# Cross attention's score product on TensorE: from fp32 to three fp32r products of high and low parts

## The chip, the cores and the metric

The kernel runs on one core of one Trainium2 chip. The metric is the device time of one execution in microseconds (us), as the median of several runs.

## The reference, cut to what matters

One decoder layer over 4 sequences of 512 rows of width 256, all in float32. Three blocks follow one another, each ending in a residual sum and a layer norm: self attention (4 heads), cross attention (16 heads of width 64 over a context of 1024 rows), and a feed-forward block that holds a small causal attention and a mixture of experts. The change is in cross attention alone:

```
q = (layer_norm(latents) @ Wq)            # 16 heads of 64, 512 queries
k, v = split(layer_norm(context) @ Wkv)   # 16 heads of 64, 1024 keys
k = apply_rope(k, cos, sin)
attn = softmax(clip(q @ k.T * 64**-0.5, -11, 11))
out = (attn @ v) @ Wo + bo                # then x = layer_norm(x + out)
```

## The kernel before, in words

The program runs four stages one after the other: self attention, cross attention, the latent attention of the feed-forward block, the experts. Each stage has one instruction stream for each engine, and streams wait for one another on semaphores written out by hand.

Cross attention (`cross_attention`, from L607) goes batch by batch (4), and in a batch through 64 steps `u`. A step is one pair of heads `p = u // 8` and one chunk of 128 keys `c = u % 8`; I call the eight steps of a head pair a group, so the stage has 32 groups. What a step does:

- TensorE, `scores` (L811): for both heads of the pair, 128 keys against 512 queries, contraction 64. Head 0 lies in partitions 0 to 63 of `kT` and `qT`, head 1 in 64 to 127. The result is in one of two halves of `p_s`. Both operands are float32.
- ScalarE (L956 to L960): the exponential of 128x1024 scores into one of four buffers `ex`.
- VectorE, `chunk` (L1068): clips the exponentials (L1073), and adds them to `acc` (L1082, not for `c = 0`), from which the sums of the softmax are made later.
- TensorE, `values` (L822): adds `v` times the clipped exponentials to `p_o`.

TensorE does two steps at a time (`for u in range(0, NU, 2)`): `scores(u)`, `scores(u + 1)`, then `values` of the two steps before, then the background work of both steps. I call this a double step; there are 128. Background work (`background`, L771) prepares the next group through two banks of `p_bg`: in the double step of `c` = 0 and 1 it fills KT 1 of the own group (the rotated keys 512 to 1023 transposed) and KV 0 of the next, in the second KV 1 and KV 2, in the third KV 3 and Q, in the fourth KT 0 of the next group (keys 0 to 511). KV and Q are products of high and low parts in fp32r already (L768: six or twelve matmuls each), KT is four transposes (L808). ScalarE takes each bank out (`evacuate`, L889) behind the exponential of its step: to `kv` (L908), `qT` (L913) or `kT` (L915), and counts `bg_act`. A fill waits until the one two before it is out (L773 and L774); the scores of `c = 0` and `c = 4` wait for the evacuations of KT and Q (L814).

What else a group holds: on VectorE two rotations (`rotate`, two operations each, L988 and L989, behind `c` = 3 and 5; GpSimd adds the halves, L757 and L758), one `divide` of a finished head pair (L1002, behind `c = 6`) and one small reciprocal (L998, behind `c = 2`). On TensorE the `sums` of a pair (L840, behind the KT 0 of most groups). Some groups have more: near the end of a batch VectorE works out statistics (L1014, L1021) and normalises the next batch's context (L1032), TensorE transposes it (L792), and in the second group of a batch TensorE does the output projection of the batch before (`project_out`, L851), which VectorE adds (L1054). In the last batch VectorE adds the output bias `bo` (L1058), and takes and applies layer norm statistics (L116 to L120, L1065).

VectorE takes its work in the order of the loop at L1097: `chunk(b, u)`, then `divide`, `invert`, `rotate`, output sums, statistics. ScalarE's order is the loop at L954: exponential, head pair out, sums out, evacuations of this step.

Of the kernel before, what the change touches and what calls it, by code (L numbers as in the profile page):

```python
# [15 lines left out]
P = 128  # L16
# [163 lines left out]
def self_attention(nc, sems, X, ident, later, ctx_dram, w_kv, w_q, x_dram, ln_g, ln_b, q_g, k_g, wqT, wkT, wvT, woT, b_o):  # L180
    with ExitStack() as ctx:
# [272 lines left out]
        def _(dve):  # L454
# [133 lines left out]

XA_SEMS = ("dve_steps", "normed", "ln_normed", "xs_ready", "ls_ready", "bg_full", "bg_act", "rot_ready",
           "kr_ready", "pool_steps", "s_full", "exp_ready", "clipped", "y_added", "added",  # L590
           "sum_full", "sum_used", "inverted", "av_done", "c_high", "l_high", "o_out", "oT_ready", "y_full")
XA_DMA_SEMS = ("c_loaded", "cx_loaded", "sums_spread", "inverse_stored", "inverse_loaded")


class CrossWeights:
# [11 lines left out]
def cross_attention(nc, sems, X, ident, weights, ctx_dram, cos, sin, lat_g, lat_b, ctx_g, ctx_b, w_o, b_o):  # L607
    with ExitStack() as ctx:
# [2 lines left out]
        wo = sc.sb("wo", [P, XP, D])  # L611
        g_in = sc.sb("g_in", [P, 2, KD])
        b_in = sc.sb("b_in", [P, 2, KD])
        bo = sc.sb("bo", [P, D])
        c2 = sc.sb("c2", [P, CT, XD])
        s2 = sc.sb("s2", [P, CT, XD])
        ones = sc.sb("ones", [P, XD])
# [10 lines left out]
        t12 = sc.sb("t12", [P, 2, 4, 2, XD])  # L628
        t1, t2 = t12[:, 0, :, :, :], t12[:, 1, :, :, :]
        cT = sc.sb("cT", [P, KD, SC])  # L630
        kT = sc.sb("kT", [P, 2, SC])
        qT = sc.sb("qT", [P, 2, S])
        ex = sc.sb("ex", [P, 4, 2, S])
        acc = sc.sb("acc", [P, 2, 2, S])
        sm = sc.sb("sm", [P, S])
# [40 lines left out]

        order = [(0, f) for f in FIRST] + [x for b in range(B) for u in range(NU) for x in fills_at(b, u)]
        no = {x: n for n, x in enumerate(order)}

        SUMS_AT = {(p + 1) * PC + PC - 1: (0, p) for p in range(XP - 2)} | {LAST + 4: (0, XP - 2), 2: (-1, XP - 1)}  # L680
        COPY_AT = {(p + 2) * PC: (0, p) for p in range(XP - 2)} | {LAST + 5: (0, XP - 2), 3: (-1, XP - 1)}
# [18 lines left out]
        @block.sync  # L700
        def _(sp):
            with nc.allow_non_contiguous_dma("small vectors"):
                for n, (g, bb) in enumerate(((ctx_g, ctx_b), (lat_g, lat_b))):
                    sp.dma_start(g_in[:, n, :], g.rearrange("(k p) -> p k", p=P)).then_inc(m["c_loaded"], 16)
                    sp.dma_start(b_in[:, n, :], bb.rearrange("(k p) -> p k", p=P)).then_inc(m["c_loaded"], 16)
                for j in range(2):
                    sp.dma_start(c2[:, :, j * 32:(j + 1) * 32], cos.rearrange("(t p) d -> p t d", p=P)).then_inc(m["c_loaded"], 16)
                    sp.dma_start(s2[:, :, j * 32:(j + 1) * 32], sin.rearrange("(t p) d -> p t d", p=P)).then_inc(m["c_loaded"], 16)
            sp.dma_start(wo[:, :, :], w_o.rearrange("(k p) n -> p k n", p=P)).then_inc(m["c_loaded"], 16)
            sp.dma_start(bo[:, :], b_o.unsqueeze(0).broadcast_to([P, D])).then_inc(m["c_loaded"], 16)  # L710

            def context(b):
                sp.wait_ge(m["c_high"], UP + b)
                sp.dma_start(cx[:, :, :], ctx_dram[b].rearrange("(t p) d -> p t d", p=P)).then_inc(m["cx_loaded"], 16)

            def invert(b, k):

                n = b * XP + k
                sp.wait_ge(m["sum_used"], UP + n + 1)
                if n > 0:  # L720
                    sp.wait_ge(m["inverted"], UP + n)
                for j in range(2):
                    sp.dma_start(spread[j * XD:(j + 1) * XD, :], sm[j * XD:j * XD + 1, :].rearrange("o (p e) -> o p e", p=XD))\
                        .then_inc(m["sums_spread"], 16)
                sp.wait_ge(m["inverted"], UP + n + 1)
                if n > 0:
                    sp.wait_ge(m["inverse_loaded"], 32 * n)
                sp.dma_start(inv_dram.rearrange("j (p e) -> (j p) e", p=XD), inverse[:, :]).then_inc(m["inverse_stored"], 16)
                sp.wait_ge(m["inverse_stored"], 16 * (n + 1))
                sp.wait_ge(m["oT_ready"], UP + n)  # L730
                for j in range(2):
                    sp.dma_start(rcp[j * XD:(j + 1) * XD, :], inv_dram[j:j + 1, :].broadcast_to([XD, S])).then_inc(m["inverse_loaded"], 16)

            context(1)
            for b in range(B):
                if b > 0:
                    invert(b - 1, XP - 1)
                for k in range(XP - 3):
                    invert(b, k)
                if b + 2 < B:  # L740
                    context(b + 2)
                for k in range(XP - 3, XP - 1):
                    invert(b, k)
            sp.wait_ge(m["inverse_loaded"], 32 * (B * XP - 1))
            sp.wait_ge(m["cx_loaded"], 16 * (B - 1))
        C_LOADS = 16 * 10

        @block.gpsimd
        def _(pool):
# [11 lines left out]
        def _(pe):  # L761
# [9 lines left out]
            def background(b, f):  # L771
                n = no[b, f]
                if n >= 2:  # L773
                    pe.wait_ge(m["bg_act"], UP + n - 1)  # L774
                out = p_bg[:, n % 2, :]
                if f == ("T", 0):
                    pe.wait_ge(m["normed"], UP + b + 1)
                if f == ("T", 4):
                    pe.wait_ge(m["ln_normed"], UP + b + 1)
                if f == ("KV", 0, 0):  # L780
                    pe.wait_ge(m["xs_ready"], UP + b + 1)
                if f == ("Q", 0):
                    pe.wait_ge(m["ls_ready"], UP + b + 1)
                if f[0] == "T":
                    i = f[1]
                    for j in range(4):
                        if i < 4:
                            k, t = divmod(4 * i + j, CT)
                            src = cx[:, t, k * P:(k + 1) * P]
                        else:  # L790
                            src = ln[:, j, (i - 4) * P:(i - 3) * P]
                        last = nc.tensor.transpose(out[:, j * P:(j + 1) * P], src, ident[:, :])  # L792
                elif f[0] == "KV":
                    _, p, i = f
                    for j in range(2):
                        t = 2 * i + j
                        last = product(out[:, j * 2 * P:(j + 1) * 2 * P],
                                       [lambda k, x=x, t=t: x[:, k, t * P:(t + 1) * P] for x in (cT_hi, cT_lo)],
                                       [lambda k, w=w: w[:, k, p, :] for w in (wkv_hi, wkv_lo)], ((0, 0), (0, 1), (1, 0)))
                elif f[0] == "Q":  # L800
                    p = f[1]
                    last = product(out, [lambda k, i=i: wq[:, i, k, p * P:(p + 1) * P] for i in range(2)],
                                   [lambda k, x=x: x[:, k, :] for x in (lT_hi, lT_lo)], ((0, 0), (0, 1), (1, 0)))
                else:
                    _, p, q = f
                    pe.wait_ge(m["kr_ready"], UP + b * ROPES + 2 * p + q + 1)
                    for j in range(4):
                        last = nc.tensor.transpose(out[:, j * P:(j + 1) * P], kv[:, p % 2, 4 * q + j, 0:P], ident[:, :])  # L808
                last.then_inc(m["bg_full"], 1)

            def scores(b, u):  # L811
                p, c = divmod(u, PC)
                if c in (0, PC // 2):
                    pe.wait_ge(m["bg_act"], UP + max(no[b, ("KT", p, c // (PC // 2))], no[b, ("Q", p)]) + 1)  # L814
                pe.wait_ge(m["exp_ready"], UP + b * NU + u - 1)
                for j in range(2):
                    rows = slice(j * XD, (j + 1) * XD)
                    last = nc.tensor.matmul(p_s[:, u % 2, j, :], kT[rows, p % 2, c * P:(c + 1) * P], qT[rows, p % 2, :],  # L818
                                            start=True, stop=True)
                last.then_inc(m["s_full"], 1)  # L820

            def values(b, u):  # L822
# [63 lines left out]
        def _(act):  # L886
            act.wait_ge(m["c_loaded"], C_LOADS)

            def evacuate(b, f):  # L889
# [19 lines left out]
                else:  # L909
                    g = b * XP + f[1]  # L910
                    act.wait_ge(m["s_full"], UP + (g - 1) * PC)
                    if f[0] == "Q":
                        ins = nc.scalar.activation(qT[:, f[1] % 2, :], src, ACT.Copy)  # L913
                    else:
                        ins = nc.scalar.activation(kT[:, f[1] % 2, f[2] * S:(f[2] + 1) * S], src, ACT.Copy)  # L915
                ins.then_inc(m["bg_act"], 1)

            def context_high(b):
# [56 lines left out]
        def _(dve):  # L975
# [79 lines left out]

            def add_bias(t0, t1):
                dve.wait_ge(m["y_added"], UP + t1 // 2)
                ch.step(nc.vector.tensor_tensor(X[:, t0:t1, :], X[:, t0:t1, :], bo[:, :].unsqueeze(1).broadcast_to([P, t1 - t0, D]), ALU.add))  # L1058

            def out_stats(t0, t1):  # L1060
                layer_norm_stats(nc, ch, [X[:, t, :] for t in range(t0, t1)], st, mv, rstd, tmp, 1e-5)
# [6 lines left out]
            def chunk(b, u):  # L1068
# [6 lines left out]
                if c >= 1:  # L1075
# [5 lines left out]
                        first = acc[:, p % 2, :, :]  # L1081
                    nc.vector.tensor_tensor(acc[:, p % 2, :, :], first, e, ALU.add).then_inc(m["added"], 1)  # L1082

            ch.start(0)
            for n in range(3):
                stats(n, 0)
# [7 lines left out]
            latents_low(0)  # L1094
            rotate(0, 0)
            rotate(0, 1)
            for b in range(B):  # L1097
                for u in range(NU):
                    chunk(b, u)
                    for x in due(DIVIDE_AT, b, u):  # L1100
                        dve.wait_ge(m["inverse_loaded"], 32 * (x[0] * XP + x[1] + 1))
                        divide(*x)
# [1073 lines left out]
```

## Time and profile before

| what | us |
|---|---|
| median of 3 runs | 1979.8 (1969.56 to 1985.31) |
| profiled execution, own time | 1973.89 |
| its span, first to last instruction | 1972.1 |
| mean granted TensorE clock | 0.913 |
| cross attention's steps | from 320.6 to about 1193 |

The profile is of one execution, 0.3% under the median; times in the rows are counted from the span's first instruction. TensorE's rows are split in PE (matmuls) and PEld (weight loads). A float32 matmul of the program is two matmul instructions of the trace, an fp32r one is a single instruction; the trace writes f32 for both.

### The profile page before, as it was taken

The numbers are of one execution on the slowest core, as the hardware profiler recorded it, in microseconds if no ns is written. First come the engines' busy times: TensorE is split into PE (matmuls) and PEld (weight loads), VectorE is DVE, ScalarE is ACT, GpSimd is POOL, SyncE is SP. The second block draws the span as 40 slices with busy tenths as digits, with TensorE's granted clock in tenths as the row PEclk, the third lists the DMA queues.
The fourth block names the chain that finished last, engine by engine and source line by source line (L and its number), as shares of the span: only waits on it lengthen the run. The fifth ranks groups of instructions, "written<-read, shape, count | busy, mean of one in ns | idle before, by whom it ended". The sixth has DMA issues, their size and how long they took to land. (4 is left out here: it accounts for less than half of the span.)

```text
span 1972.1 us, 25541 instructions
## 1 busy us (share of the span) xinstructions
PE 1588.0 (81%) x8522; PEld 951.8 (48%) x8522; DVE 1177.4 (60%) x2236; ACT 858.1 (44%) x1497; POOL 267.9 (14%) x230
## 2 busy tenths in 40 slices
PE   3688847999999999999999985587777867319991
PEld 2455425555455444554465433364545555306771
DVE  5544475778757877578756875766655564601114
ACT  1455514455535454355535531264645554203332
POOL 3100001211122112121112110100000000152220
PEclk9998868999999999999999987698988999559996
DMA  3100001000100010000000001500000000621214
GB/s 112 40 1 1 1 8 49 6 12 12 33 6 12 12 33 12 6 12 12 12 6 12 12 7 61 116 1 1 0 0 0 0 1 1 219 97 60 65 60 138
DMA packets 63243, 61.56 MB, mean 31 GB/s; under 512 B 20544, under 2 KB 54336, under 8 KB 62880
## 3 DMA queue, kind: packets, MB, share of 16 engines
q1 hardware_dynamic: 59728, 50.83, 8.9%
q0 software_dynamic: 3408, 9.34, 1.3%
q8 instruction: 62, 1.02, 0.2%
q14 instruction: 45, 0.37, 0.1%
HBM read 41.21 MB, written 18.81 MB: 30 GB/s over the span
## 5 line engine op out<-in xcount | busy, mean ns | idle before, releaser
L1073 DVE TENSOR_SCALAR xa_ex<-xa_ex 128x1024 f32<-128x1024 f32 x256 | 183.4, 716 | 181.0 <-ACT xa_ex L960 179.5
L960 ACT ACTIVATE xa_ex<-xa_p_s 128x1024 f32<-128x1024 f32 x256 | 261.1, 1023 | 45.1 <-PE xa_p_s L818 44.8
L818 PE MATMUL xa_p_s<-xa_qT,xa_kT 64*128 64x512 f32 x1024 | 255.9, 617 | 10.2 <-ACT xa_kT L915 5.7
L829 PE MATMUL xa_p_o<-xa_ex,xa_kv 128*64 128x512 f32 x1024 | 252.8, 612 | 13.8 <-DVE xa_ex L1073 13.8
L1082 DVE TENSOR_TENSOR xa_acc<-xa_acc,xa_ex 128x1024 f32<-128x1024 f32 x192 | 256.1, 1334 | 6.6
L908 ACT ACTIVATE xa_kv<-xa_p_bg 128x512 f32<-128x512 f32 x128 | 77.1, 602 | 230.7 <-PE xa_p_bg L768 230.6
L1546 ACT ACTIVATE la_prob<-la_p_s,la_nmx 128x512 f32<-128x512 f32 (+3 forms) x256 | 126.2, 532 | 108.3 <-DVE la_nmx L1682 106.3
L757 POOL TENSOR_TENSOR xa_kv<-xa_t 128x256 f32<-128x256 f32 x64 | 67.2, 1050 | 725.6 <-DVE xa_t L989 725.6
L1682 DVE TENSOR_REDUCE la_nmx<-la_p_s 128x1 f32<-128x512 f32 (+3 forms) x256 | 114.6, 485 | 77.3 <-PE la_p_s L1404 76.7
L829 PEld LDWEIGHTS xa_p_o<-xa_ex,xa_kv 128*64 128x64 f32 x1024 | 61.7, 137 | 188.1 <-issue 149.0
L818 PEld LDWEIGHTS xa_p_s<-xa_qT,xa_kT 64*128 64x128 f32 x1024 | 87.0, 185 | 116.9 <-issue 58.8
L1415 PE MATMUL la_p_tp<-ident,la_prob 128*128 128x128 f32 x640 | 110.3, 291 | 25.0 <-DVE la_big L1669 6.9
L768 PE MATMUL xa_p_bg<-xw_wkv_hi,xa_cT_hi 128*128 128x256 f32 x512 | 113.4, 303 | 7.7 <-ACT xa_cT L902 4.1
L768 PEld LDWEIGHTS xa_p_bg<-xw_wkv_hi,xa_cT_hi 128*128 128x128 f32 x512 | 78.8, 191 | 63.0 <-issue 50.3
L2094 DVE COPY me_hT<-me_p_ht 128x512 f32<-128x512 f32 x39 | 27.0, 692 | 133.2 <-PE me_p_ht L1937 133.2
L1403 PE MATMUL la_p_s<-la_kT,la_qT 128*128 128x512 f32 (+3 forms) x256 | 97.5, 418 | 7.2 <-DVE X L1713 5.0
L768 PE MATMUL xa_p_bg<-xw_wkv_lo,xa_cT_hi 128*128 128x256 f32 x512 | 102.5, 281 | 0.0
L768 PE MATMUL xa_p_bg<-xw_wkv_hi,xa_cT_lo 128*128 128x256 f32 x512 | 102.3, 281 | 0.0
L915 ACT ACTIVATE xa_kT<-xa_p_bg 128x512 f32<-128x512 f32 x64 | 38.3, 598 | 143.4 <-PE xa_p_bg L808 143.4
L758 POOL TENSOR_TENSOR xa_kv<-xa_t 128x256 f32<-128x256 f32 x64 | 93.9, 1467 | 0.0
L1415 PEld LDWEIGHTS la_p_tp<-ident,la_prob 128*128 128x128 f32 x640 | 71.5, 148 | 35.2 <-DVE la_big L1669 7.6
L768 PEld LDWEIGHTS xa_p_bg<-xw_wkv_lo,xa_cT_hi 128*128 128x128 f32 x512 | 78.9, 189 | 0.0
(305 smaller groups left out, 2734.9 us busy)
## 6 DMA issues: line engine op xcount, KB each, us to landing
xa_rcp<-xa_inverse_rows SPq DMA_DIRECT2D x62, 128.0 KB, 2.8
rows<-la_blank SPq DMA_DIRECT2D x39, 129.0 KB, 6.3
me_xt<-rows SPq DMA_DIRECT2D x39, 129.0 KB, 2.1
xw_cx<-in_ctx SPq DMA_DIRECT2D x4, 1024.0 KB, 5.4
me_w1s<-in_L_ffn_w SPq DMA_DIRECT2D x8, 512.0 KB, 10.7
me_w2s<-in_L_ffn_w SPq DMA_DIRECT2D x8, 512.0 KB, 10.5
me_w1s<-routed SPq DMA_DIRECT2D x8, 512.0 KB, 8.0
xw_cx<-in_L_xattn_Wkv SPq DMA_DIRECT2D x4, 512.0 KB, 5.4
```

Of the source, the lines that this page charges most:

```text
L758: nc.gpsimd.tensor_tensor(kr[:, :, :, 32:64], t1[:, :, :, 32:64], t2[:, :, :, 0:32], ALU.add).then_inc(m["kr_ready"], 1)
L768: last = nc.tensor.matmul(out, xx(k), ww(k), start=(n == 0), stop=(n == len(steps) - 1))
L818: last = nc.tensor.matmul(p_s[:, u % 2, j, :], kT[rows, p % 2, c * P:(c + 1) * P], qT[rows, p % 2, :], start=True, stop=True)
L829: last = nc.tensor.matmul(p_o[j * XD:(j + 1) * XD, :], kv[:, p % 2, c, P + j * XD:P + (j + 1) * XD], ex[:, u % 4, j, :], start=(c == 0), s ...
L908: ins = nc.scalar.activation(kv[:, p % 2, 2 * i:2 * i + 2, :], src.rearrange("p (t n) -> p t n", t=2), ACT.Copy)
L960: nc.scalar.activation(ex[:, u % 4, :, :], p_s[:, u % 2, :, :], ACT.Exp, scale=XD ** -0.5).then_inc(m["exp_ready"], 1)
L1073: nc.vector.tensor_scalar(e, e, LO, HI, ALU.max, ALU.min).then_inc(m["clipped"], 1)
L1082: nc.vector.tensor_tensor(acc[:, p % 2, :, :], first, e, ALU.add).then_inc(m["added"], 1)
L1403: nc.tensor.matmul(p_s[:, bank, c0:c0 + nk], qT[:, h, i * P:(i + 1) * P], kT[:, h // 2, 0:nk], start=True, stop=False)
L1415: last = nc.tensor.transpose(bank[:, col:col + P], prob[:, h % NB_P, FIRST[i] + j * P:FIRST[i] + (j + 1) * P], ident[:, :])
L1546: last = nc.scalar.activation(prob[:, s % NB_P, FIRST[i]:FIRST[i] + nk], p_s[:, BANK[more][("S", s, n)], c0:c0 + nk], ACT.Exp, bias=nmx[:, ...
L1682: last = nc.vector.tensor_reduce(nmx[:, s, i:i + 1], p_s[:, BANK[more][("S", s, n)], c0:c0 + nk], AX.X, ALU.max, negate=True)
```

## The change

`kT` and `qT` become two tiles each, a high part (rounded to fp32r by ScalarE's copy out of the bank) and a low part (the bank minus the high part, a new VectorE operation). Scores become three products: high by high, high by low, low by high, summed in `p_s`. For each product both heads are issued one behind the other, each in its 64 rows. The low parts are taken by a new function `low`, which VectorE calls right behind `chunk` in the step of the fill, ahead of `divide`, `invert` and `rotate`. The scores of `c = 0` and `c = 4` now wait for the low parts, and so does a fill whose bank held a Q or KT two fills before. The output bias `bo` has no tile of its own any more: SP loads it into the context's buffer in the last batch.

```
+        split = [x for x in order if x[1][0] in ("Q", "KT")]
+        split_no = {x: n for n, x in enumerate(split)}
...
-            sp.dma_start(bo[:, :], b_o.unsqueeze(0).broadcast_to([P, D])).then_inc(m["c_loaded"], 16)
...
             for b in range(B):
+                if b == B - 1:
+                    sp.wait_ge(m["c_high"], UP + B)
+                    sp.dma_start(bo, b_o.unsqueeze(0).broadcast_to([P, D])).then_inc(m["bias_loaded"], 16)
...
                 if n >= 2:
                     pe.wait_ge(m["bg_act"], UP + n - 1)
+                    if order[n - 2] in split_no:
+                        pe.wait_ge(m["bg_low"], UP + split_no[order[n - 2]] + 1)
...
                 if c in (0, PC // 2):
-                    pe.wait_ge(m["bg_act"], UP + max(no[b, ("KT", p, c // (PC // 2))], no[b, ("Q", p)]) + 1)
+                    pe.wait_ge(m["bg_low"], UP + max(split_no[b, ("KT", p, c // (PC // 2))], split_no[b, ("Q", p)]) + 1)
                 pe.wait_ge(m["exp_ready"], UP + b * NU + u - 1)
-                for j in range(2):
-                    rows = slice(j * XD, (j + 1) * XD)
-                    last = nc.tensor.matmul(p_s[:, u % 2, j, :], kT[rows, p % 2, c * P:(c + 1) * P], qT[rows, p % 2, :],
-                                            start=True, stop=True)
+                for n, (k, q) in enumerate(((kT_hi, qT_hi), (kT_hi, qT_lo), (kT_lo, qT_hi))):
+                    for j in range(2):
+                        rows = slice(j * XD, (j + 1) * XD)
+                        last = nc.tensor.matmul(p_s[:, u % 2, j, :], k[rows, p % 2, c * P:(c + 1) * P], q[rows, p % 2, :],
+                                                start=(n == 0), stop=(n == 2))
...
+            def low(b, f):
+
+                n = no[b, f]
+                g = b * XP + f[1]
+                dve.wait_ge(m["bg_act"], UP + n + 1)
+                dve.wait_ge(m["s_full"], UP + (g - 1) * PC)
+                if f[0] == "Q":
+                    high, out = qT_hi[:, f[1] % 2, :], qT_lo[:, f[1] % 2, :]
+                else:
+                    part = slice(f[2] * S, (f[2] + 1) * S)
+                    high, out = kT_hi[:, f[1] % 2, part], kT_lo[:, f[1] % 2, part]
+                nc.vector.tensor_tensor(out, p_bg[:, n % 2, :], as32(high), ALU.subtract).then_inc(m["bg_low"], 1)
...
             rotate(0, 0)
             rotate(0, 1)
+            low(0, ("Q", 0))
+            low(0, ("KT", 0, 0))
             for b in range(B):
                 for u in range(NU):
                     chunk(b, u)
+                    for x in fills_at(b, u):
+                        if x in split_no:
+                            low(*x)
                     for x in due(DIVIDE_AT, b, u):
```

## Rows read from the trace of the kernel before

**Rows 1.** The page: TensorE's busy share; granted clock in 40 slices, in tenths.
```profile
PE 1588.0 (81%) x8522; PEld 951.8 (48%) x8522; DVE 1177.4 (60%) x2236; ACT 858.1 (44%) x1497; POOL 267.9 (14%) x230
...
PEclk9998868999999999999999987698988999559996
```

**Rows 2.** Busy time by stretch: us, each engine's busy (x), PEclk, DMA, GB/s.
```profile
320.00:1188.00 868.00, 840.51 (x4344) 437.61 (x4346) 631.60 (x891) 420.10 (x561) 157.15 (x126) 0.99 0.04 13
...
615.95:640.73 24.78, 24.78 (x133) 12.53 (x131) 18.23 (x22) 12.61 (x18) 5.58 (x5) 1.00 0.04 13
```

**Rows 3.** Timeline of TensorE in a plain group: start, us, line, names, count.
```profile
634.32 0.63 PE L768 MATMUL xa_p_bg<-xa_lT_lo,xw_wq 128*128 128x512 f32 x2
634.78 0.63 PE L768 MATMUL xa_p_bg<-xa_lT_hi,xw_wq 128*128 128x512 f32 x2
635.34 1.99 PE L818 MATMUL xa_p_s<-xa_qT,xa_kT 64*128 64x512 f32 x8
637.26 1.94 PE L829 MATMUL xa_p_o<-xa_ex,xa_kv 128*64 128x512 f32 x8
639.13 0.66 PE L808 MATMUL xa_p_bg<-ident,xa_kv 128*128 128x128 f32 x4
639.72 1.08 PE L840 MATMUL xa_p_sum<-xa_acc,xa_ones 128*64 128x512 f32 x4
640.73 1.99 PE L818 MATMUL xa_p_s<-xa_qT,xa_kT 64*128 64x512 f32 x8
```

**Rows 4.** Timeline of TensorE's weight loads within one double step of scores.
```profile
707.21 0.19 PEld L818 LDWEIGHTS xa_p_s<-xa_qT,xa_kT 64*128 64x128 f32 x2 [0.24 <-issue]
...
707.64 0.19 PEld L818 LDWEIGHTS xa_p_s<-xa_qT,xa_kT 64*128 64x128 f32 x2 [0.23 <-issue]
```

**Rows 5.** Timeline of VectorE in the last double step of the plain group.
```profile
635.60 0.69 DVE L1073 TENSOR_SCALAR xa_ex<-xa_ex 128x1024 f32<-128x1024 f32 x1 [1.37 <-ACT xa_ex L960]
...
637.47 0.68 DVE L988 TENSOR_TENSOR xa_t<-xa_kv,xa_c 128x512 f32<-128x512 f32 x1
638.07 0.69 DVE L989 TENSOR_TENSOR xa_t<-xa_kv,xa_s 128x512 f32<-128x512 f32 x1
...
639.39 1.63 DVE L1082 TENSOR_TENSOR xa_acc<-xa_acc,xa_ex 128x1024 f32<-128x1024 f32 x1
640.94 1.21 DVE L1002 TENSOR_TENSOR xa_oT<-xa_oT,xa_rcp 128x512 f32<-128x512 f32 x1
...
646.82 0.69 DVE L1073 TENSOR_SCALAR xa_ex<-xa_ex 128x1024 f32<-128x1024 f32 x1 [2.20 <-ACT xa_ex L960]
```

**Rows 6.** Groups of VectorE instructions by form: count, busy, mean ns.
```profile
L1054 DVE TENSOR_TENSOR X<-xa_p_sum,X 128x512 f32<-128x512 f32 x6 | 4.2, 692 | 46.1 <-PE xa_p_sum L851 46.1
```

**Rows 7.** Timeline of ScalarE in the same double step and the next.
```profile
635.45 0.60 ACT L913 ACTIVATE xa_qT<-xa_p_bg 128x512 f32<-128x512 f32 x1
...
639.82 0.60 ACT L915 ACTIVATE xa_kT<-xa_p_bg 128x512 f32<-128x512 f32 x1 [2.28 <-PE xa_p_bg L808]
...
645.21 0.60 ACT L915 ACTIVATE xa_kT<-xa_p_bg 128x512 f32<-128x512 f32 x1 [1.79 <-PE xa_p_bg L808]
```

**Rows 8.** Timeline of TensorE at other ends of groups, with idle time before.
```profile
343.28 2.05 PE L818 MATMUL xa_p_s<-xa_qT,xa_kT 64*128 64x512 f32 x8 [0.69 <-ACT xa_kT L915]
...
442.43 1.99 PE L818 MATMUL xa_p_s<-xa_qT,xa_kT 64*128 64x512 f32 x8
...
499.65 1.13 PE L818 MATMUL xa_p_s<-xa_qT,xa_kT 64*128 64x512 f32 x4 [1.33 <-ACT xa_ex L960]
...
1136.82 3.44 PE L829 MATMUL xa_p_o<-xa_ex,xa_kv 128*64 128x512 f32 x8 [3.81 <-DVE xa_ex L1073]
```

**Rows 9.** Timeline of VectorE at the end of the fifth group.
```profile
443.76 0.69 DVE L1002 TENSOR_TENSOR xa_oT<-xa_oT,xa_rcp 128x512 f32<-128x512 f32 x1
```

**Rows 10.** Busy time by stretch, around two of these idle times (columns as in 2).
```profile
1136.80:1140.30 3.50, 3.48 (x9) 0.70 (x10) 3.46 (x4) 0.00 (x0) 0.00 (x0) 0.58 0.02 5
...
497.20:505.50 8.30, 6.27 (x34) 2.96 (x32) 6.51 (x9) 5.80 (x7) 0.16 (x1) 1.00 0.40 127
```

More of the change, by code:

```diff
@@ L590 @@
            "kr_ready", "pool_steps", "s_full", "exp_ready", "clipped", "y_added", "added",
-           "sum_full", "sum_used", "inverted", "av_done", "c_high", "l_high", "o_out", "oT_ready", "y_full")
-XA_DMA_SEMS = ("c_loaded", "cx_loaded", "sums_spread", "inverse_stored", "inverse_loaded")
+           "sum_full", "sum_used", "inverted", "av_done", "bg_low", "c_high", "l_high", "o_out", "oT_ready", "y_full")
+XA_DMA_SEMS = ("c_loaded", "cx_loaded", "bias_loaded", "sums_spread", "inverse_stored", "inverse_loaded")
 class CrossWeights:
@@ L613, in cross_attention @@
         b_in = sc.sb("b_in", [P, 2, KD])
-        bo = sc.sb("bo", [P, D])
+        bo = cx[:, 0, :]
         c2 = sc.sb("c2", [P, CT, XD])
@@ L630, in cross_attention @@
         cT = sc.sb("cT", [P, KD, SC])
-        kT = sc.sb("kT", [P, 2, SC])
-        qT = sc.sb("qT", [P, 2, S])
+        kT_hi = sc.sb("kT_hi", [P, 2, SC], F32R)
+        kT_lo = sc.sb("kT_lo", [P, 2, SC], F32R)
+        qT_hi = sc.sb("qT_hi", [P, 2, S], F32R)
+        qT_lo = sc.sb("qT_lo", [P, 2, S], F32R)
         ex = sc.sb("ex", [P, 4, 2, S])
@@ L745, in _ @@
             sp.wait_ge(m["cx_loaded"], 16 * (B - 1))
-        C_LOADS = 16 * 10
+        C_LOADS = 16 * 9
         @block.gpsimd
@@ L912, in evacuate @@
                     if f[0] == "Q":
-                        ins = nc.scalar.activation(qT[:, f[1] % 2, :], src, ACT.Copy)
+                        ins = nc.scalar.activation(qT_hi[:, f[1] % 2, :], src, ACT.Copy)
                     else:
-                        ins = nc.scalar.activation(kT[:, f[1] % 2, f[2] * S:(f[2] + 1) * S], src, ACT.Copy)
+                        ins = nc.scalar.activation(kT_hi[:, f[1] % 2, f[2] * S:(f[2] + 1) * S], src, ACT.Copy)
                 ins.then_inc(m["bg_act"], 1)
@@ L1057, in add_bias @@
                 dve.wait_ge(m["y_added"], UP + t1 // 2)
-                ch.step(nc.vector.tensor_tensor(X[:, t0:t1, :], X[:, t0:t1, :], bo[:, :].unsqueeze(1).broadcast_to([P, t1 - t0, D]), ALU.add))
+                dve.wait_ge(m["bias_loaded"], 16)
+                ch.step(nc.vector.tensor_tensor(X[:, t0:t1, :], X[:, t0:t1, :], bo.unsqueeze(1).broadcast_to([P, t1 - t0, D]), ALU.add))
             def out_stats(t0, t1):
```

## The prediction

> **What bounds the kernel now.** I read the page first, then the busy time by stretch, then the timelines of one group engine by engine. The page shows TensorE busy for 81% of the span at a clock near full in the middle slices [rows 1]. The stretch of cross attention's steps says why: of 868 us TensorE is busy 840.5, VectorE 631.6, ScalarE 420.1, at a granted clock of 0.99, the higher of the two levels, 2.4 GHz; in a plain group (24.78 us) TensorE is busy all the time and VectorE 18.2 us [rows 2]. The reader is to see that a group lasts as long as TensorE's own work, and that VectorE has about 6.5 us free in it. The timeline then shows the four kinds of work without a gap: from scores to values 1.92 us (635.34 to 637.26), values 1.87, KT 0 and sums 1.60, and the next group's scores at 640.73 [rows 3].
>
> What matters as much is where that next score stands against VectorE. KT 0 is evacuated from 639.82 to 640.42 [rows 7], behind the sums of TensorE, so today the scores at 640.73 wait for nothing. VectorE at that moment is still adding step 6 (639.39, 1.63 us) and begins its divide only at 640.94 [rows 5].
>
> **Scores on TensorE.** Now one pass over both heads takes 0.43 us (707.21 to 707.64; the two loads of each pass start together, so the halves run side by side) [rows 4]. A double step is four passes, 1.72 of the 1.92 us; 0.20 is the first load and the turn to the next kind of work, and stays. After, a double step is six passes of 512 columns in fp32r. The trace has fp32r at 512 columns only over the whole array: two in 0.46 us (634.32 to 634.78), 0.23 each [rows 3]. It has no fp32r in half the rows. From below a pass is half of the fp32 pass, 0.215 us; from above the two heads run one behind the other, 0.46 us. I take 0.23, the row with the same type and columns, because fp32 in halves shows that halves run side by side. Then 6 x 0.23 = 1.38: **a double step gains 0.34 us**; all 128 would gain 43.5 us. What is late next where this gain is real is again TensorE, so it counts in full there.
>
> The Trainium skill ("TensorE: Matmul & The Clock Gate", section "Back-to-back issue gap") puts a warm stream at N/2.4 + 2.5 ns, 216 ns for 512 columns. The row shows 230 for fp32r. By the page the sum below would be 87 x 6 x 0.014 = 7 us lower, by the row it is as it stands.
>
> **Low parts on VectorE.** 96 new operations (32 Q, 64 KT), each 128x512, one operand in PSUM. The nearest row is L1054, the same shape with PSUM: 0.69 us; the next one starts 0.60 behind such an operation [rows 5, 6]. From below nothing; from above 1.21, what the divide takes at 640.94 while GpSimd's rotation runs [rows 5]. I take 0.69. Three a group are 2.1 us, which the free 6.5 us would hold; so by busy time alone they cost nothing. But a position decides, not the sum:
>
> - KT 1: VectorE sits idle for 2.20 us before 646.82, and ScalarE's copy is out at 645.81 [rows 5, 7]. The low part fits; values of that step come a double step later. Cost 0. A fill that now waits for this low part comes a double step later too. Cost 0.
> - Q: the copy ends at 636.05 [rows 7], VectorE reaches it behind the add, where the rotation stands now (637.47). It moves everything behind it by 0.60.
> - KT 0: **the scores of the next group wait for it**, and it comes in VectorE's order behind clip and add of step 6, in the place of the divide. So it starts at 640.94 + 0.60 = 641.54, ends 0.69 later, and with 0.05 for the semaphore scores start at 642.28 instead of 640.73: **1.55 us late**. The start of this chain, the clip at 635.60, hangs on ScalarE and through it on TensorE's KV 3, so it keeps its distance to the double step. TensorE alone would be ready at 640.73 - 0.34; it idles 1.9 us, and the gain of that double step is lost.
>
> Behind the waiting scores the values of steps 6 and 7 queue on TensorE, and ScalarE waits for them; behind the low part on VectorE the divide and the clip of step 7 are 1.3 us later, but values of step 7 come some 2.5 us behind the late scores and find it done.
>
> **A plain group** is then 3 x -0.34 + 1.55 = +0.5 us: the change loses more at the group's end than it gains in the rest.
>
> **The 31 ends of groups,** by the same rule (start of what stands behind the add of step 6, plus 1.34, minus the start of the scores; the rows of the first and the fifth group stand for the others, which are read in the same way):
> - 11 plain ones: 11 x 1.55 = 17.1.
> - 4 at a batch's first group, where no sums cover the copy (scores already wait 0.69, at 343.28 [rows 8]): 1.8 each, 7.2.
> - 3 behind an output projection: 0.6 each, 1.9.
> - 3 in the fifth group, with four statistics more on VectorE: 443.76 + 1.34 - 442.43 = 2.7 [rows 8, 9], but the next double step no longer waits for VectorE and gives 1.7 back: 3.0 together.
> - 3 in the sixth (normalising): 3.2, 1.4 back: 5.4. 3 in the seventh: 0.85, all given back. 3 at a batch's end: 0.5 each, 1.6. One in the last batch, where VectorE normalises 12 tiles: 7.3, 6.9 back: 0.4.
> - The start of the stage: 0.9.
>
> Together +37.5. The double steps that keep their gain are 128 less 31 at ends and 10 counted above: 87 x 0.34 = 29.6. **Net +8 us.** Two costs come on top. In the fifth and sixth groups VectorE is nearly full, and a low part more there I put at 2 us in all. And at their six ends TensorE would idle about 3 us: after 3.81 us idle the values took 3.44 instead of 1.94, at a clock of 0.58; after 1.33 us the clock stayed 1.00 [rows 3, 8, 10]. 1.5 us for four of six is 6. **Sum +16 us.**
>
> Other parts cost nothing: the bias is one 128 KB load less at the start and one at the start of the last batch, behind a semaphore long raised, so SP's inversions queued behind it are held by one issue, and steps 0 to 40 lie between it and its use; the copies out of the banks keep their shape. If that cover were gone, it would be some 3 us once.
>
> The profiled execution took 1973.9, so 1990 on its terms; the median shown is 0.3% above it, and on that it is **1996 us, +0.8%**. A measurement of this kernel tells about 1% from no change.
>
> **Rivals.**
> 1. *The halves don't run side by side in fp32r* (the change doesn't do what it says). Six passes become twelve, 0.46 per product: +1.04 a double step. 87 x 1.04 + 37.5 + 10 x 1.38 = +142, **2122 us**. For it: no row of fp32r in half the rows, and 0.43 us for 512 columns at 2.4 GHz are two cycles a column where 0.23 is about one, so each half would need twice the feed. Against: fp32 halves are side by side to a few ns. 12%.
> 2. *The clock falls at every end of a group,* as idle times grow to 1.9 us and more. For it: 3.81 us did it; against: 1.33 us did not [rows 10]. 25 more ends x 1.5 = 38 on top of 16: **2034 us**. 12%.
> 3. *The low part is ready in time.* This is the side of a gain: VectorE would have to begin KT 0's low part before 639.65 in the time of the rows, 1.9 us earlier than I work out; then all 128 double steps keep 0.34 and only the start costs: -43, **1937 us**. For it: VectorE has 6.5 us free in a group, 1.37 of it just ahead of this chain [rows 5]. Against: that wait is for an exponential behind KV 3, and the order on the engine is fixed. 18%, with cases half way.
>
> **How the numbers follow.** The forecast's case holds 58%. Its own range is 1980 to 2020: passes of 0.215 take 8 us off, low parts slowed as the divide is add 0.5 for each of some 20 ends, 10 us, and the clock at six ends is 0 to 9. Of it 40 lie within 1%, 18 above. Faster is rival 3 without its mildest part, 16; within 1% is 40 + 2; slower is 18 + 12 + 12 = 42. The range for 8 in 10 takes in rival 2 and most half-way cases of rival 3, and leaves rival 1 out: 1945 to 2050.
>
> **What would show it.** L818 with 1536 matmuls in place of 1024; passes of both heads starting together every 0.23 us (rival 1: every 0.23 us a single one). In the waits, scores held by the new VectorE subtraction some 31 times for 1.9 us or more, a row that does not exist now. Plain groups of 25.2 to 25.4 us, their first three double steps 0.34 shorter, the last longer by about 1.55. VectorE busy 66 us more in the stage. Granted clock at plain ends near 1.00 (rival 2: 0.6). Plain groups under 24 us with no wait for the subtraction would make the forecast wrong (rival 3).

## The result and the profile after

The changed kernel takes **2039.64 us** (median of 4 runs, 2026.58 to 2041.5) beside 1982.53 for the kernel before: ratio **1.0287 [1.0223, 1.0351]**, 2.9% slower. The forecast was 1996 us, +0.8%: the sign and the late scores are there, the size is off by more than a factor of three. The time lies next to rival 2 (2034 us), which had 12%. It is inside the range of 1945 to 2050 only because that range took in rival 2; the range of the forecast's own case, 1980 to 2020, it misses.

The page of the kernel after, beside [rows 1]: busy share of TensorE, granted clock in 40 slices, and the groups of the scores (busy us, mean ns | idle before, and what ended it).

```profile
PE 1589.9 (78%) x9034; PEld 1017.7 (50%) x9034; DVE 1227.9 (60%) x2332; ACT 854.6 (42%) x1497; POOL 270.5 (13%) x230
...
PEclk9998859999999999998999989688897989559996
...
L827 PE MATMUL xa_p_s<-xa_qT_hi,xa_kT_hi 64*128 64x512 f32 x512 | 119.7, 464 | 72.5 <-DVE xa_kT_lo L1105 70.8
...
L827 PE MATMUL xa_p_s<-xa_qT_hi,xa_kT_lo 64*128 64x512 f32 x512 | 107.4, 415 | 0.0
L827 PE MATMUL xa_p_s<-xa_qT_lo,xa_kT_hi 64*128 64x512 f32 x512 | 106.5, 412 | 0.0
```

There are 1536 matmuls in three products, and in front of the first kind 70.8 us of idle time on TensorE, ended by the new subtraction on VectorE. The waits of TensorE (us in total, times, longest) say how often:

```profile
PE xa_p_s L827 <- DVE xa_kT_lo L1105: 70.8, 32, 6.4
```

Thirty-two times: once a group, the start of the stage included. The timeline of TensorE shows one such end of a plain group, where [rows 3] show it before, then three other places of the same kernel.

```profile
390.61 0.51 PE L827 MATMUL xa_p_s<-xa_qT_hi,xa_kT_hi 64*128 64x512 f32 x2
390.95 0.40 PE L827 MATMUL xa_p_s<-xa_qT_lo,xa_kT_hi 64*128 64x512 f32 x2
391.19 0.40 PE L827 MATMUL xa_p_s<-xa_qT_hi,xa_kT_lo 64*128 64x512 f32 x2
...
392.21 1.94 PE L838 MATMUL xa_p_o<-xa_ex,xa_kv 128*64 128x512 f32 x8
394.08 0.66 PE L816 MATMUL xa_p_bg<-ident,xa_kv 128*128 128x128 f32 x4
394.67 1.08 PE L849 MATMUL xa_p_sum<-xa_acc,xa_ones 128*64 128x512 f32 x4
397.55 0.50 PE L827 MATMUL xa_p_s<-xa_qT_hi,xa_kT_hi 64*128 64x512 f32 x2 [1.80 <-DVE xa_kT_lo L1105]
397.88 0.39 PE L827 MATMUL xa_p_s<-xa_qT_lo,xa_kT_hi 64*128 64x512 f32 x2
...
398.92 0.63 PE L827 MATMUL xa_p_s<-xa_qT_lo,xa_kT_hi 64*128 64x512 f32 x2
...
399.91 2.73 PE L838 MATMUL xa_p_o<-xa_ex,xa_kv 128*64 128x512 f32 x8
...
544.29 0.63 PE L816 MATMUL xa_p_bg<-ident,xa_kv 128*128 128x128 f32 x4 [1.20 <-POOL xa_kv L764]
...
1130.44 0.50 PE L827 MATMUL xa_p_s<-xa_qT_hi,xa_kT_hi 64*128 64x512 f32 x2 [1.82 <-DVE xa_kT_lo L1105]
...
1222.44 0.50 PE L827 MATMUL xa_p_s<-xa_qT_hi,xa_kT_hi 64*128 64x512 f32 x2 [1.80 <-DVE xa_kT_lo L1105]
```

Read from the top: "x2" is the pair of heads, which starts together, and a pair follows every 0.23 to 0.24 us once the first is under way. From the first score to the first value it now takes 1.60 us where it took 1.92. Then the idle time of 1.80 us, as the forecast had it. What it had not is below: the passes behind the idle time grow from 0.39 to 0.63 us, and eight matmuls of values take 2.73 us in place of 1.94. VectorE in the same stretch, beside [rows 5]:

```profile
390.86 0.69 DVE L1083 TENSOR_SCALAR xa_ex<-xa_ex 128x1024 f32<-128x1024 f32 x1 [1.05 <-ACT xa_ex L969]
...
392.73 0.68 DVE L1105 TENSOR_TENSOR xa_qT_lo<-xa_p_bg,xa_qT_hi 128x512 fp32r<-128x512 f32 x1
...
394.54 0.69 DVE L1083 TENSOR_SCALAR xa_ex<-xa_ex 128x1024 f32<-128x1024 f32 x1
395.25 1.64 DVE L1092 TENSOR_TENSOR xa_acc<-xa_acc,xa_ex 128x1024 f32<-128x1024 f32 x1
396.81 0.68 DVE L1105 TENSOR_TENSOR xa_kT_lo<-xa_p_bg,xa_kT_hi 128x512 fp32r<-128x512 f32 x1
397.41 0.67 DVE L1011 TENSOR_TENSOR xa_oT<-xa_oT,xa_rcp 128x512 f32<-128x512 f32 x1
398.01 0.68 DVE L1083 TENSOR_SCALAR xa_ex<-xa_ex 128x1024 f32<-128x1024 f32 x1
```

KT 0's low part stands in the divide's old place, 5.95 us behind the clip at 390.86 (before: 5.34), and ends at 397.49, 0.06 ahead of the scores. The stretches (us, busy of TensorE, weight loads, VectorE, ScalarE, GpSimd, then PEclk, DMA, GB/s) show the clock of that end, and then the three stages from the first scores on:

```profile
390.60:395.50 4.90, 4.90 (x29) 2.15 (x28) 4.57 (x7) 2.47 (x5) 0.80 (x1) 1.00 0.00 0
395.60:397.50 1.90, 0.15 (x2) 0.00 (x0) 1.90 (x3) 0.69 (x1) 1.87 (x2) 1.00 0.00 0
397.50:401.50 4.00, 3.95 (x16) 1.97 (x18) 3.02 (x4) 1.51 (x2) 0.00 (x0) 0.58 0.00 0
401.50:404.60 3.10, 3.10 (x24) 2.03 (x20) 0.64 (x1) 1.33 (x2) 0.00 (x0) 0.99 0.02 1
320.60:1277.90 957.30, 852.59 (x4942) 509.99 (x4942) 703.89 (x1052) 419.23 (x562) 158.85 (x126) 0.95 0.05 13
1277.90:1738.00 460.10, 338.86 (x2280) 236.77 (x2280) 272.79 (x559) 223.57 (x474) 11.19 (x8) 0.86 0.07 16
1738.00:2039.00 301.00, 187.09 (x803) 135.39 (x802) 81.51 (x307) 83.38 (x198) 72.46 (x79) 0.77 0.32 105
```

The same two stretches of the kernel before:

```profile
320.60:1229.70 909.10, 862.81 (x4430) 452.81 (x4430) 653.95 (x958) 421.94 (x562) 157.04 (x127) 0.98 0.05 14
1229.70:1675.90 446.20, 331.85 (x2280) 232.17 (x2280) 273.53 (x559) 224.23 (x474) 11.19 (x8) 0.89 0.07 16
```

The granted clock is 1.00 up to the idle time and 0.58 in the mean of the 4 us behind it, so at the lower of its two levels (1.2 GHz, 0.5) for most of them; then it is back. A plain group (the one from 370.66 to 397.55) takes 26.9 us: its double steps are 7.01, 6.48, 6.47 and 6.93, where 5.79, 6.81, 6.79 and 5.38 stood before.

**Where the time went.** The profiled executions differ by 67.1 us (2040.98 to 1973.89). Cross attention, from its first scores to the next stage, takes 957.3 where it took 909.1: **+48.2**. What follows takes 761.3 where it took 742.4, +18.9, at a lower granted clock (latent attention 0.86, before 0.89), though none of its code changed. In the profiles of the ten kernels below this rest lies anywhere from 742 to 763 us, and with only the bias moved it is 748.5. It is not mere scatter between executions: the first kernel below has the stage as short as before (908.7) and is still 0.64% slower in its median, clear of noise, with a rest of 762.7 us at a clock of 0.82 where the kernel before has 742.4 at 0.85. What sets the clock of the later stages is not shown. The medians differ by 57.1 us, so some 9 of them lie there unexplained; what follows explains the 48.2. Below, "stage" is always this length of cross attention in a kernel's profiled execution.

### The profile page after: what moved, and what is told of

Read it like the earlier page. It is cut to its first block and busy times, and to the rows that moved or that the text cites. A ratio compares the mean times of both kernels' runs of the same rounds, so it can differ in the third digit from the quotient of the medians.

```text
span 2039.2 us, 26790 instructions
## 1 busy us (share of the span) xinstructions
PE 1589.9 (78%) x9034; PEld 1017.7 (50%) x9034; DVE 1227.9 (60%) x2332; ACT 854.6 (42%) x1497; POOL 270.5 (13%) x230
## 3 DMA queue, kind: packets, MB, share of 16 engines
q8 instruction: 66, 1.08, 0.2%
## 5 line engine op out<-in xcount | busy, mean ns | idle before, releaser
L838 PE MATMUL xa_p_o<-xa_ex,xa_kv 128*64 128x512 f32 x1024 | 271.7, 655 | 5.8 <-DVE xa_ex L1083 5.8
L827 PE MATMUL xa_p_s<-xa_qT_hi,xa_kT_hi 64*128 64x512 f32 x512 | 119.7, 464 | 72.5 <-DVE xa_kT_lo L1105 70.8
L838 PEld LDWEIGHTS xa_p_o<-xa_ex,xa_kv 128*64 128x64 f32 x1024 | 66.5, 147 | 142.6 <-issue 119.2
L827 PEld LDWEIGHTS xa_p_s<-xa_qT_hi,xa_kT_hi 64*128 64x128 f32 x512 | 50.1, 192 | 126.0 <-DVE xa_kT_lo L1105 93.9
L827 PE MATMUL xa_p_s<-xa_qT_hi,xa_kT_lo 64*128 64x512 f32 x512 | 107.4, 415 | 0.0
L827 PE MATMUL xa_p_s<-xa_qT_lo,xa_kT_hi 64*128 64x512 f32 x512 | 106.5, 412 | 0.0
L924 ACT ACTIVATE xa_kT_hi<-xa_p_bg 128x512 fp32r<-128x512 f32 x64 | 38.2, 597 | 155.6 <-PE xa_p_bg L816 155.6
```

Of the source, the lines that this page charges most:

```text
L827: last = nc.tensor.matmul(p_s[:, u % 2, j, :], k[rows, p % 2, c * P:(c + 1) * P], q[rows, p % 2, :], start=(n == 0), stop=(n == 2))
L838: last = nc.tensor.matmul(p_o[j * XD:(j + 1) * XD, :], kv[:, p % 2, c, P + j * XD:P + (j + 1) * XD], ex[:, u % 4, j, :], start=(c == 0), s ...
```

## The experiments

All edits are on the changed kernel unless said. Ratios are to the kernel before, run on the same chip.

**The wait alone.** Scores take the high parts three times, so that they need no low part and wait only for ScalarE's copies, as before; the subtractions stay. Each of the three starts anew, so one product of high parts is left. (The product lacks its low parts.)

```
-  pe.wait_ge(m["bg_low"], UP + max(split_no[...KT...], split_no[...Q...]) + 1)
+  pe.wait_ge(m["bg_act"], UP + max(no[...KT...], no[...Q...]) + 1)
-  for n, (k, q) in enumerate(((kT_hi, qT_hi), (kT_hi, qT_lo), (kT_lo, qT_hi))):
+  for n, (k, q) in enumerate(((kT_hi, qT_hi), (kT_hi, qT_hi), (kT_hi, qT_hi))):
```

> This kernel multiplies the high parts three times (the last product stays, so the low parts are left out of the scores) and lets the scores wait for the copies again; the 96 subtractions on VectorE and the 1536 matmuls stay. Theory (the wait for KT 0's low part is the cost): no scores late at group ends, no fall of the clock, each of the 128 double steps of scores 0.34 us shorter than before, plain groups of 23.4 us instead of 24.8: 43 us under the kernel before, about 1940 us. Rival (the subtractions load VectorE, or the fp32r passes themselves are dear): still over 1982 us, most likely near the 2040 us of the changed kernel.

Measured: 1990.96 us, 1.0064 [1.0039, 1.009], stage 908.7. The wait with all that hangs on it is worth 957.3 - 908.7 = 48.6 us. But the gain that should then have appeared did not: I had expected some 50 us less. TensorE's timeline of this kernel shows where it stuck, at the start of a plain group and behind the end of a fifth:

```profile
392.13 1.08 PE L838 MATMUL xa_p_o<-xa_ex,xa_kv 128*64 128x512 f32 x4
393.62 1.08 PE L838 MATMUL xa_p_o<-xa_ex,xa_kv 128*64 128x512 f32 x4 [0.41 <-DVE xa_ex L1083]
...
444.61 1.87 PE L838 MATMUL xa_p_o<-xa_ex,xa_kv 128*64 128x512 f32 x4 [3.22 <-DVE xa_ex L1083]
```

Scores come in time, but the values of step 7 now wait for their clip, which stands behind the low part and the divide on VectorE: 0.41 us in a plain group, 3.22 where VectorE has statistics to do, and there the four values behind it take 1.87 us where they take 1.08 elsewhere. In all, TensorE's values wait 34.3 us for clips here and 13.8 in the kernel before. So the subtractions have a second price, apart from the wait.

**That second price.** As in the experiment just shown, and without any subtraction; fills no longer wait for one either. (Low parts are neither taken nor used.)

```
-  if order[n - 2] in split_no:
-      pe.wait_ge(m["bg_low"], ...)
...
-  low(0, ("Q", 0))
-  low(0, ("KT", 0, 0))
...
-  for x in fills_at(b, u):
-      if x in split_no:
-          low(*x)
```

> Three fp32r products of the high parts (the last one stays; low parts are left out), scores wait for the copies, and no subtraction on VectorE at all: the TensorE part of the change alone. Theory (without the subtractions only the 0.34 us a double step remain): cross attention 40 to 43 us shorter than before, about 1938 us, and some 40 us less than the kernel that keeps the subtractions without the wait, so that their load alone eats the gain. Rival (the gain is lost elsewhere on TensorE or ScalarE, for example in the first double step of a group): within 10 us of that kernel, 1980 us or more.

Measured: 1956.35 us, 0.9868 [0.9844, 0.9891], stage 882.2. Against the experiment before, the subtractions on VectorE cost 908.7 - 882.2 = **26.5 us** even when TensorE never waits for one (no such row is left in its waits). And the passes alone bring 909.1 - 882.2 = **26.9 us**, not 43: the plain group falls to 23.46 us, as 4 x 0.33 says, but in groups where VectorE is nearly full TensorE's gain turns into a wait. TensorE behind a fifth group's end, and then the whole sixth group by stretch:

```profile
442.20 1.08 PE L836 MATMUL xa_p_o<-xa_ex,xa_kv 128*64 128x512 f32 x4 [2.03 <-DVE xa_ex L1081]
```

```profile
437.50:463.40 25.90, 23.87 (x148) 13.73 (x146) 24.71 (x60) 12.50 (x18) 2.54 (x4) 1.00 0.04 11
```

VectorE is busy 24.71 of 25.90 us there, against 18.11 of 23.40 in a plain group of this kernel: there the bound has moved to VectorE.

**The clock behind the idle time.** 16 spare transposes into a free bank stand ahead of the late scores and wait for their bank as a fill does; nothing else changes.

```
+  if c == 0 and (b > 0 or u > 0):
...
+      for j in range(16):
+          nc.tensor.transpose(p_bg[:, n % 2, ...], ident[:, :], ident[:, :])
```

> The changed kernel, with 16 spare transposes on TensorE (about 1.75 us) ahead of the scores that wait for KT 0's low part, into a bank that the next fill overwrites. Theory (the clock falls because TensorE idles 1.8 us at the group's end): scores start as late as in the changed kernel, last double step still 6.9 us, but the double step behind it takes 5.45 instead of 7.05 us at a granted clock of 1.00; 23 ends x 1.6 = 36 us less than the changed kernel, about 2004 us. Rival (the slow double step has another cause: the subtraction of KT 1, the turn to fp32r): it stays at 7.05 us and the time at 2040 or above.

Measured: 2011.87 us, 1.0175 [1.0128, 1.0222], stage 929.7. TensorE's timeline and the stretch of the double step behind the end:

```profile
392.45 1.97 PE L827 MATMUL xa_p_bg<-ident 128*128 128x128 f32 x16
394.34 0.51 PE L834 MATMUL xa_p_s<-xa_qT_hi,xa_kT_hi 64*128 64x512 f32 x2
...
395.94 1.94 PE L845 MATMUL xa_p_o<-xa_ex,xa_kv 128*64 128x512 f32 x8
...
399.81 0.50 PE L834 MATMUL xa_p_s<-xa_qT_hi,xa_kT_hi 64*128 64x512 f32 x2
```

```profile
394.30:399.80 5.50, 5.50 (x38) 3.43 (x36) 3.61 (x5) 2.81 (x4) 0.00 (x0) 1.00 0.02 4
```

The scores are as late as before (last double step 6.96), but the next double step takes 5.47 us in place of 7.03, at a clock of 1.00, and does the same work. With more work on TensorE the stage is 957.3 - 929.7 = **27.6 us** shorter: that is the clock's part, less what the transposes cost by themselves. The first double steps behind the 20 ends at which the changed kernel's clock fell are 32.4 us shorter together (hardly any of it from the one in the last batch, where 4.59 us stay idle and the clock falls here too); but behind the output projections the last double step grows from 5.98 to 6.95 us, three times. Four spare transposes in place of sixteen:

> As the kernel with 16 spare transposes, but with 4, which leaves about 1.35 us idle ahead of the late scores instead of 1.80. Theory (the length of the idle time decides over the clock): the clock stays at 1.00 behind plain ends, their first double step 5.47 us, cross attention within 3 us of the 929.7 us with 16 transposes. Rival (any gap ahead of fp32r passes lowers the clock): first double steps of 7 us and cross attention at 957 us as in the changed kernel.

Measured: 2010.31 us (2 runs), 1.0178 [1.0105, 1.0251], stage 931.7. The idle time at plain ends falls only to 1.23 us, and the double step behind is 5.45 there too; at the end of each batch's first group it stayed long (2.4 us idle) and the clock still fell. But behind longer idle times, 3.17 to 3.22 us where the sixth groups end, it held all three times; TensorE at one of them, and its stretch:

```profile
475.58 0.50 PE L834 MATMUL xa_p_s<-xa_qT_hi,xa_kT_hi 64*128 64x512 f32 x2 [3.17 <-DVE xa_kT_lo L1112]
```

```profile
475.60:479.60 4.00, 4.00 (x25) 2.08 (x26) 3.60 (x6) 1.51 (x2) 0.00 (x0) 1.00 0.01 1
```

**Is it fp32r?** The changed kernel with its subtractions and its wait, but with one fp32 score product, as before, on the high parts. (Low parts are taken and waited for, and not used.)

```
-  for n, (k, q) in enumerate(((kT_hi, qT_hi), (kT_hi, qT_lo), (kT_lo, qT_hi))): ...
+  last = nc.tensor.matmul(p_s[:, u % 2, j, :], as32(kT_hi[rows, ...]), as32(qT_hi[rows, ...]),
                           start=True, stop=True)
```

> The changed kernel with scores as one fp32 product of the high parts, as the kernel before has it (the low parts are taken and waited for, and left out of the product). Theory (place and wait of KT 0's subtraction make the loss): double steps of scores as long as before, the last one of a plain group 6.93 us as in the changed kernel, 31 ends worth +37 us, 2016 us, if the clock holds at idle times of 1.55 us; if it falls there as it does behind 1.8 us, another 30 to 40, 2050 us. Rival (the fp32r passes, with half as many cycles a column, are what draws the clock down or costs the time): near the kernel before, under 1995 us.

Measured: 2039.16 us, 1.0284 [1.0249, 1.0319], stage 960.1. At plain ends the clock held (first double step 5.79), which the expectation put at 2016 us, yet the time is nearer to the 2050 that it gave for a fallen clock: the late ends cost 960.1 - 909.1 = 51.0 us without a fall of the clock at plain ends, where my sum had 37.5 + 2 + 6 = 45.5 for the same things. (At five other ends, behind 2.59 to 6.05 us, the clock fell.) That fp32 kept its clock at plain ends could be the type of the passes or the shorter idle time, 1.49 us. So once more with the subtraction behind the divide:

```
-  for x in fills_at(b, u): ... low(*x)      # ahead of divide
   for x in due(DIVIDE_AT, b, u): divide(*x)
+  for x in fills_at(b, u): ... low(*x)      # behind it
```

> The fp32 kernel with the wait, with the low parts taken behind the divide instead of ahead of it: the idle time at plain ends grows from 1.5 to about 2.1 us (to 2.6 where the divide is slowed by GpSimd). Theory (the length decides, whatever the type): the clock falls behind these ends in fp32 too, the first double step takes 7.3 to 7.9 us instead of 5.79, the last 7.5 to 8.1 instead of 6.94; 20 to 23 ends of about 2.5 us more, cross attention 1005 to 1020 us instead of 960. Rival (the fp32r passes draw the clock down): the first double step stays at 5.79 us, cross attention 975 to 985 us.

Measured: 2077.82 us (2 runs), 1.052 [1.0378, 1.0662], stage 993.3, between the two answers. TensorE's timeline at five ends:

```profile
376.59 1.99 PE L826 MATMUL xa_p_s<-xa_qT_hi,xa_kT_hi 64*128 64x512 f32 x8 [1.49 <-DVE xa_kT_lo L1104]
...
404.04 2.93 PE L826 MATMUL xa_p_s<-xa_qT_hi,xa_kT_hi 64*128 64x512 f32 x6 [2.61 <-DVE xa_kT_lo L1104]
...
651.77 2.82 PE L826 MATMUL xa_p_s<-xa_qT_hi,xa_kT_hi 64*128 64x512 f32 x8 [2.61 <-DVE xa_kT_lo L1104]
...
680.87 1.56 PE L826 MATMUL xa_p_s<-xa_qT_hi,xa_kT_hi 64*128 64x512 f32 x6 [2.61 <-DVE xa_kT_lo L1104]
...
708.91 1.56 PE L826 MATMUL xa_p_s<-xa_qT_hi,xa_kT_hi 64*128 64x512 f32 x6 [3.20 <-DVE xa_kT_lo L1104]
```

Six fp32 matmuls take 2.93 us behind an idle time of 2.61 and 1.56 behind one of the same length. So the clock falls under fp32 as well, and it doesn't take fp32r passes; whether they make a fall more likely is not shown. But the same idle time lowers the clock at one end and not at another: even 3.20 us did not at 708.91, nor 3.17 us under fp32r above, where 1.80 did in the changed kernel. The length of the idle time alone doesn't say which; that stays open.

**Where the subtraction stands.** Between clip and add of its step, in place of behind the add:

```
   nc.vector.tensor_scalar(e, e, LO, HI, ALU.max, ALU.min).then_inc(m["clipped"], 1)
+  for x in fills_at(b, u):
+      if x in split_no: low(*x)
   dve.wait_ge(m["clipped"], UP + b * NU + u + 1)
```

> The changed kernel with the subtraction called between the clip and the add of its step instead of behind both. Theory (VectorE's order sets when the scores start): KT 0's low part begins when ScalarE's copy is out, scores of the next group start 5.5 us after those of the last double step instead of 6.94, TensorE idles about 0.5 us and the clock stays at 1.00. Plain groups of about 23.9 us; the total 20 to 30 us under the kernel before, 1953 to 1963 us. Rival (VectorE's load, not its order, is the cost): no change from 2040 us.

Measured: 1979.83 us, 0.9988 [0.996, 1.0016], stage 903.9. One move takes 53 us off the stage. TensorE's timeline at a plain end:

```profile
392.67 0.50 PE L827 MATMUL xa_p_s<-xa_qT_hi,xa_kT_hi 64*128 64x512 f32 x2 [0.41 <-DVE xa_kT_lo L1108]
```

0.41 us idle in place of 1.80, and plain groups of 24.0 us. It is some 20 us short of what I had expected. Most of that lies in groups that are now longer than before instead of shorter: the fifth and sixth take 25.4 and 27.6 us (24.8 and 26.1 before), with VectorE busy 21.9 and 26.8 of them, and the first group of each later batch 27.5 (25.8 before).

KT 0 filled ahead of the values on TensorE, and its low part taken ahead of step 6's clip (the other low parts stand between clip and add, as in the experiment just shown):

```
   scores(b, u + 1)
+  if u % PC == PC - 2:
+      for x in fills_at(b, u): background(*x)
...
+      if x in split_no and c != PC - 2: low(*x)     # between clip and add
...
+  for x in fills_at(b, u):
+      if x in split_no and u % PC == PC - 2: low(*x)
   chunk(b, u)
```

> The changed kernel with KT 0 filled ahead of the values in the last double step of a group, and its low part taken ahead of the clip of that step; other low parts between clip and add. Theory: the low part is ready before the values and sums are done, nothing waits at group ends, all 128 double steps keep 0.34 us: plain groups of 23.4 us, about 1940 us, and somewhat under the kernel with the subtraction ahead of the add. Rival (VectorE's load is the cost): no change from 2040 us.

Measured: 1969.38 us, 0.9962 [0.9938, 0.9986], stage 901.7, far from 1940. At plain ends scores are no longer late (last double step 4.90), but the double step behind takes 6.28, where values wait for step 7's clip, as in the first experiment. That clip stands behind the divide; so the divide goes one step later:

```
-  DIVIDE_AT = {(p + 2) * PC + 6: ...
+  DIVIDE_AT = {(p + 2) * PC + 7: ...
```

> The kernel that fills KT 0 early, with the divide one step later (behind the add of step 7). Theory (the values of step 7 wait for a clip that stands behind low part, add and divide on VectorE): the first double step of most groups falls from 6.28 to about 5.5 us in some 14 groups, 8 to 11 us less, 1958 to 1962 us. Rival (it waits for something else): no change from 1969 us.

Measured: **1958.36 us, 0.9885 [0.9856, 0.9914]**, stage 889.6. It does the whole computation of the change and is 1.1% faster than the kernel before. A plain group of it:

```profile
390.70:414.20 23.50, 23.50 (x148) 13.97 (x146) 19.48 (x25) 12.50 (x17) 4.64 (x5) 1.00 0.05 12
```

TensorE is busy all the time again, in a group 1.3 us shorter than before, at full clock, with VectorE busy 19.48.

**The bias alone.** The kernel before, with only the bias load moved.

```
-  sp.dma_start(bo[:, :], b_o...).then_inc(m["c_loaded"], 16)
...
+  if b == B - 1:
+      sp.wait_ge(m["c_high"], UP + B)
+      sp.dma_start(bo, b_o...).then_inc(m["bias_loaded"], 16)
```

> The kernel before with the output bias loaded into the context's buffer in the last batch, as the change does it, and nothing else of the change. Theory: no effect, 1979 us within 1%, cross attention 909 us within 2; the stages behind it between 740 and 765 us, as they were in the profiles so far. Rival (the moved load holds the inversions on SP or the bias in the last batch): the groups of the last batch longer by several us.

Measured: 1983.5 us, 0.9995 [0.9978, 1.0013], stage 908.7. It is worth nothing.

**The bill of the stage,** from these differences:

| part | us | from |
|---|---|---|
| fp32r passes on TensorE | -26.9 | 882.2 - 909.1 |
| subtractions on VectorE, nobody waiting | +26.5 | 908.7 - 882.2 |
| scores waiting for them | +21.0 | 929.7 - 908.7 |
| clock behind these waits, less the cost of the spare transposes | +27.6 | 957.3 - 929.7 |
| together | +48.2 | 957.3 - 909.1 |

The parts are not independent (the first experiment has falls of the clock of its own where the fifth and sixth groups end; by the 32.4 us of first double steps the clock's part would be some 5 us larger and the waiting as much smaller), so the split of the last three is good to some 5 us.

## Why the prediction was right or wrong

**Passes: right.** 0.23 to 0.24 us a pass with both halves side by side; from scores to values it took 1.60 us against 1.92 before, and a double step in the middle of a group got 0.33 us shorter (0.34 forecast). Rival 1 falls. The 216 ns that the prediction quotes is given by the Trainium skill ("TensorE: Matmul & The Clock Gate", section "Back-to-back issue gap") for isolated matmuls; the stream here stays above it.

**The late scores: right, where and why.** KT 0's low part ends behind clip, add and Q's subtraction; TensorE idles 1.80 us (1.9 forecast); the last double step is 6.93 us where 5.38 + 1.55 = 6.93 was forecast. Moving the subtraction ahead of the add removes most of the wait, which shows that its place, not its duration, sets it.

**The clock at plain ends: wrong; this step cost most.** The prediction had "it idles 1.9 us" and "Granted clock at plain ends near 1.00", from two rows: 1.33 us did not lower it, 3.81 did [rows 10]. 1.9 lay between, and I put the whole gap on the safe side. Eight values in a row stand 1.35 us from first start to last at full clock; going by these and the passes, the clock fell behind 20 of the 31 ends. The first double step behind such a plain end, nine of the eleven, took 7.0 to 7.1 us where 5.45 was forecast, 1.6 more. Filling the idle time took 27.6 us off; the forecast had 6 for it. Rival 2 had the mechanism and the price of an end (1.5); where it differs is that 11 ends kept their clock, nine of them behind 0.86 to 1.58 us idle and two plain ones (1130.44 and 1222.44) behind 1.82 and 1.80.

**Where VectorE is nearly full: right in kind, mis-sized.** By the kernel whose idle time is filled the change would cost 20.6 us in the stage with the clock held at all ends but one, where my sum without its clock term had 10. So of the 32 us by which the stage is over the forecast's 16 the clock holds some 22 and these places some 10. Three places hold most of it. For the batch's end I had costed Q's subtraction, which pushes the rotations back by 0.60, at nothing, but behind two subtractions GpSimd's rotated keys come so late that TensorE waits 1.20 us for them (544.29), three times; without any subtraction the same wait is 0.6. In the last batch 7.3 late less 6.9 back became 7.8 late (18.59 for 10.76) less 4.1 back (8.23 for 12.28). The ends of the fifth and sixth groups, 2.7 and 3.2 late by forecast, came out at 2.98 and 3.56 (8.36 and 8.94 for 5.38).

**Rival 3's price: wrong.** It gave 1937 us for a low part in time, with all 128 double steps keeping 0.34. Even without any subtraction the passes bring 26.9 us, and with them in their place and no wait, nothing (1990.96 us). The step that failed is "values of step 7 come some 2.5 us behind the late scores and find it done": true only while the scores are late. Once they are not, the clip of step 7 is what is late next.

**VectorE's 66 us** came out as 50 (703.89 against 653.95): the next operation starts 0.60 us behind a subtraction, 96 x 0.60 = 57.6, and the divides take 7.0 less. Of these 32, 13 took 1.2 us before, as the one at 640.94 [rows 5]; now none takes over 0.7, and in the plain group GpSimd's rotation, which ran beside it before, is all but over when it starts (397.41). **Bias and copies: nothing,** as forecast.

The Trainium skill ("TensorEngine Tiling (Array Packing)", section "PSUM Bottleneck") says that packing makes TensorE faster but not the emptying of its banks. Both kernels here pack the two heads, so no run tests the packing itself, but a faster pass went the same way: scores got 0.33 us shorter a double step, ScalarE's copy out of a bank stayed at 0.60 us, and each bank of Q and KT is now read a second time, for 0.68 us on VectorE (392.73, 396.81).

## What to carry to other kernels

When work is added to an engine with time to spare, look where the new operation stands in that engine's order and who waits for it and for what is now behind it: here the same subtraction cost 2.9% behind the add and, with its fill and the divide moved too, the change gained 1.1%. An idle time put into a busy TensorE is to be priced with the clock behind it: a row where a shorter gap kept the clock doesn't show that a longer one will. A gain per step was kept only in stretches where the sped-up engine was the bound; count the steps where another is nearly full before multiplying.

## What the runs showed of the hardware that I had not expected

The granted clock fell after an idle time as short as 1.80 us (0.58 over the next 4 us), and yet held after one of 1.82 in the same kernel, after 3.17 to 3.22 in the one with four spare transposes and after 3.20 in an fp32 one. Work of no use in the idle time paid: 31 x 16 transposes more, and the median was 2011.87 us where it had been 2039.64. Two fp32r products in different rows of the array start together, and a pair of 512 columns follows every 0.23 to 0.24 us, about the same as one fp32r product over all rows [rows 3].
